# Pairwise dot products: pairs packed inside each partition behind a VectorE transpose, stores issued by ScalarE

## What was changed

A unit is now 32 tiles, and there are two PSUM slots. VectorE transposes 32x32 blocks (feature by tile) from PSUM into `turned`, so that a partition holds all 1,024 products of one sample. ScalarE then copies 31 runs of 16, with a step of 33, which are the sample's 496 pairs, into `packed`. A group is 14 units and is one store, issued by ScalarE; the last two units are a store of their own. SyncE issues loads alone, of 4 MB each (two new units), in a ring of four, the last one in four parts.

```diff
-TILES_PER_UNIT = 16
+TILES_PER_UNIT = 32
-SLOTS = 4
+SLOTS = 2
+RUNS = FEATS - 1
+RUN = FEATS // 2
+DIAGONAL = FEATS + 1
-UNITS_PER_LOAD = 3
+UNITS_PER_LOAD = 2
 LOAD_RING = 4
-UNITS_PER_GROUP = 18
+UNITS_PER_GROUP = 14
 # TensorE, ahead of a unit
-for n in range(COPIERS):
-    pe.wait_ge(copied[n], units + 1)
+pe.wait_ge(squares_turned, (turn * PE_TURN + b * UNITS_PER_LOAD + unit + 1) * MEMBERS)
 # VectorE
-copy_all(dve, nc.vector.tensor_copy, 0)
+with dve.Fori(0, UNITS // SLOTS) as turn:
+    for slot in range(SLOTS):
+        dve.wait_ge(dots_ready, turn * SLOTS + slot + 1)
+        for m in range(MEMBERS):
+            dve.wait_ge(pairs_packed, (turn * SLOTS + slot) * MEMBERS + m + 1)
+            squares = gram[:, slot, :].rearrange("p (t m j) -> p m j t", m=MEMBERS, j=FEATS)[:, m]
+            rows = turned[:, m, :].rearrange("p (j i) -> p j i", i=FEATS)
+            nc.vector.transpose(rows, squares).then_inc(squares_turned, 1)
 # ScalarE
-copy_all(act, nc.scalar.copy, 1, store_whole)
+def pack(units, place):
+    for m in range(MEMBERS):
+        act.wait_ge(squares_turned, (units + SLOTS) * MEMBERS + m + 1)
+        for s in range(m, SAMPLES_PER_TILE, MEMBERS):
+            rows = slice(s * FEATS, (s + 1) * FEATS)
+            after = turned[rows, m, 1:1 + RUNS * DIAGONAL].rearrange("p (j c) -> p j c", c=DIAGONAL)
+            to = place(rows).rearrange("p (j c) -> p j c", c=RUN)
+            done = nc.scalar.copy(to, after[:, :, 0:RUN])
+        done.then_inc(pairs_packed, 1)
+def store_group(units, buffer, group_out):
+    for n in range(UNITS_PER_GROUP):
+        pack(units + n, lambda rows: packed[rows, buffer, n, :])
+    wait_packed(units + UNITS_PER_GROUP)
+    rows = packed[:, buffer, :, :].rearrange("p n c -> p (n c)")
+    act.dma_start(group_out, rows).then_inc(stored[buffer], 16)
+with act.Fori(0, GROUP_TURNS) as turn:
+    for buffer in range(PACKS):
+        act.wait_ge(stored[buffer], turn * 16 + 16)
+        ...
+        store_group(units, buffer, group_out)
+...
+for n in range(LAST_UNITS):
+    pack(UNITS - LAST_UNITS + n, lambda rows: last[rows, n, :])
+wait_packed(UNITS)
+act.dma_start(last_out, last[:, :, :].rearrange("p n c -> p (n c)")).then_inc(last_stored, 16)
 # SyncE
 for n in range(LOADS):
+    b = n % LOAD_RING
+    read = (n - LOAD_RING + 1) * UNITS_PER_LOAD
     if read > 0:
         sp.wait_ge(dots_ready, read)
+    if n < LOADS - 1:
+        sp.dma_start(x[:, b, :], x_dram[n]).then_inc(x_loaded[b], 16)
+    ...
-    for q in ORDER[behind:behind + STORES_PER_LOAD]:
-        ...
```

More of the change, by code:

```diff
@@ L95, in _, with dots @@
         def _(pe):
-            def dots(b, units):
-                for n in range(COPIERS):
-                    pe.wait_ge(copied[n], units + 1)
+            def dots(b, unit, turn):
+                slot = unit % SLOTS
+                pe.wait_ge(squares_turned, (turn * PE_TURN + b * UNITS_PER_LOAD + unit + 1) * MEMBERS)
                 for t in range(TILES_PER_UNIT):
+                    part, other = divmod(unit * TILES_PER_UNIT + t, TILES_PER_PART)
+                    if b == LOAD_RING - 1 and part > 0 and other == 0:
+                        pe.wait_ge(later_loaded[part - 1], turn * 16 + 16)
@@ L101, in dots @@
                     for half in range(TILE_COLS // PAIR_COLS):
[L102 to L168, removed]
@@ L170, in wait_copied @@
-        def wait_copied(eng, units):
-            for n in range(COPIERS):
-                eng.wait_ge(copied[n], units + SLOTS)
+                        first = unit * UNIT_COLS + t * TILE_COLS + half * PAIR_COLS
+                        cols = slice(first, first + PAIR_COLS)
+                        own = gram[half * PAIR_COLS:(half + 1) * PAIR_COLS, slot, t * PAIR_COLS:(t + 1) * PAIR_COLS]
+                        done = nc.tensor.matmul(own, x[:, b, cols], x[:, b, cols], start=True, stop=True)
@@ L175, in _ @@
+                done.then_inc(dots_ready, 1)
+            with pe.Fori(0, LOADS // LOAD_RING) as turn:
+                for b in range(LOAD_RING):
+                    pe.wait_ge(x_loaded[b], turn * 16 + 16)
+                    for unit in range(UNITS_PER_LOAD):
+                        dots(b, unit, turn)
         @block.vector
         def _(dve):
-            copy_all(dve, nc.vector.tensor_copy, 0)
+            dve.sem_inc(squares_turned, SLOTS * MEMBERS)
+            with dve.Fori(0, UNITS // SLOTS) as turn:
[6 more added lines that the diff above has]
+                        nc.vector.transpose(rows, squares).then_inc(squares_turned, 1)
@@ L179, in _ @@
         @block.scalar
         def _(act):
-            def store_whole(n):
-                wait_copied(act, UNITS - WHOLE_UNITS + n + 1)
-                act.dma_start(whole_out[n], whole[:, n, :, :]).then_inc(whole_stored[n], 16)
-            copy_all(act, nc.scalar.copy, 1, store_whole)
+            def pack(units, place):
[7 more added lines that the diff above has]
+                    done.then_inc(pairs_packed, 1)
@@ new lines, in wait_packed @@
+            def wait_packed(units):
+                act.wait_ge(pairs_packed, (units + 1) * MEMBERS)
+            def store_group(units, buffer, group_out):
[4 more added lines that the diff above has]
+                act.dma_start(group_out, rows).then_inc(stored[buffer], 16)
+            act.sem_inc(pairs_packed, MEMBERS)
@@ new lines, in _ @@
+            for b in range(PACKS):
+                act.sem_inc(stored[b], 16)
+            with act.Fori(0, GROUP_TURNS) as turn:
+                for buffer in range(PACKS):
+                    act.wait_ge(stored[buffer], turn * 16 + 16)
+                    units = turn * GROUP_TURN + buffer * UNITS_PER_GROUP
+                    group_out = out[bass.ds(turn * PACKS + buffer, 1)].rearrange("g p c -> p (g c)")
+                    store_group(units, buffer, group_out)
+            act.wait_ge(stored[0], GROUP_TURNS * 16 + 16)
@@ L187, in _ @@
+            store_group(GROUP_TURNS * GROUP_TURN, 0, out[GROUPS - 1])
+            for n in range(LAST_UNITS):
+                pack(UNITS - LAST_UNITS + n, lambda rows: last[rows, n, :])
+            wait_packed(UNITS)
+            act.dma_start(last_out, last[:, :, :].rearrange("p n c -> p (n c)")).then_inc(last_stored, 16)
         @block.sync
         def _(sp):
-            def load_single(u):
-                sp.dma_start(x[:, RING - SINGLES + u, :], first_x[u]).then_inc(single_loaded[u], 16)
@@ L193, in load @@
[L193 to L198, removed]
-                size = ROWS * WINDOWS[q] * tiles
-                to = out[bass.ds(first * TILE_SIZE + ROWS * sum(WINDOWS[:q]) * tiles, size)]
-                windows = packed[q:PARTITIONS:FOURS, buffer, (SHARED * q + 1) * tiles:(SHARED * q + 1 + WINDOWS[q]) * tiles]
-                sp.dma_start(to.rearrange("(p c) -> p c", p=ROWS), windows).then_inc(stored[buffer], 16)
@@ L204, in _ @@
-            for u in range(SINGLES):
-                load_single(u)
             for n in range(LOADS):
-                read = SINGLES + (n - LOAD_RING + 1) * UNITS_PER_LOAD
+                b = n % LOAD_RING
+                read = (n - LOAD_RING + 1) * UNITS_PER_LOAD
                 if read > 0:
                     sp.wait_ge(dots_ready, read)
-                part = n % LOAD_RING
-                if n < LOADS - PARTED_LOADS:
-                    load(n, slice(0, UNITS_PER_LOAD), x_loaded[part])
-                    for later in later_loaded.get(part, []):
-                        sp.sem_inc(later, 16)
-                else:
-                    for u in range(UNITS_PER_LOAD):
-                        load(n, slice(u, u + 1), later_loaded[part][u - 1] if u else x_loaded[part])
-                group, other = divmod(read - 1 - FIRST_UNITS, UNITS_PER_GROUP)
-                if group >= 0:
-                    if other == 0:
-                        wait_copied(sp, FIRST_UNITS + group * UNITS_PER_GROUP)
-                    behind = other // UNITS_PER_LOAD * STORES_PER_LOAD
-                    for q in ORDER[behind:behind + STORES_PER_LOAD]:
-                        if group == 0:
-                            store(0, FIRST_TILES, 1, q)
-                        else:
-                            store(FIRST_TILES + (group - 1) * TILES_PER_GROUP, TILES_PER_GROUP, (group - 1) % PACKS, q)
@@ L231, in _ @@
-            wait_copied(sp, LAST_START)
-            for q in ORDER:
-                store((LAST_START - UNITS_PER_GROUP) * TILES_PER_UNIT, TILES_PER_GROUP, 0, q)
-            wait_copied(sp, LAST_START + LAST_UNITS)
-            for q in ORDER:
-                store(LAST_START * TILES_PER_UNIT, LAST_TILES, 1, q)
-            sp.wait_ge(stored[1], (GROUP_TURNS + 2) * FOURS * 16)
-            sp.wait_ge(stored[0], (GROUP_TURNS + 1) * FOURS * 16)
-            for n in range(WHOLE_UNITS):
-                sp.wait_ge(whole_stored[n], 16)
+                if n < LOADS - 1:
+                    sp.dma_start(x[:, b, :], x_dram[n]).then_inc(x_loaded[b], 16)
+                    if b == LOAD_RING - 1:
```

(60 more changed lines are left out.)

58 lines of the change are left out of this document (21 added, 37 removed).

## The program it belongs to

```python
# r_x: (16384, 32, 128) float32
dot = jnp.einsum('bnd,bmd->bnm', x, x)     # 32x32 products of each sample
iu, ju = jnp.triu_indices(32, k=1)
flat = dot[:, iu, ju]                      # the 496 pairs i < j of each sample
return flat
```

## Where the time went without the edit

| what | value |
|---|---|
| time, median of 3 | 720.49 us |
| the profiled execution: time, span | 720.71 us, 718.9 us |
| busy: TensorE, VectorE, ScalarE | 543.4, 482.9, 405.6 us |
| bytes moved, mean rate | 304.81 MB, 424 GB/s |
| chain that ended last: DMA, TensorE | 69%, 26% |

### Its profile

The page is one execution under the profiler, slowest core; times in us unless marked ns, Lnnn a source line. Parts: engine busy times, 40 slices in busy tenths (PEclk is TensorE's granted clock), DMA queues, the critical chain, the costliest instruction groups (busy, mean ns, idle before and its releaser), DMA issues.

```text
span 718.9 us, 36129 instructions
## 1 busy us (share of the span) xinstructions
PE 543.4 (76%) x16384; PEld 534.5 (74%) x16384; DVE 482.9 (67%) x1016; ACT 405.6 (56%) x1017; POOL 0.2 (0%) x4
## 2 busy tenths in 40 slices
PE   5669987887787787677877876976777778777784
PEld 5669977887787787677877876976777778777784
DVE  3458976676666686575875776766856657668664
ACT  3447765565555565564665565655646546556554
POOL 0000000000000000000000000000000000000000
PEclk9889998999999999998999899999999999999998
DMA  9999999999999999999999999999999999999996
GB/s 385 419 425 423 428 436 428 432 432 427 432 432 427 431 432 430 432 432 428 433 429 432 432 431 434 430 427 434 430 431 432 434 428 429 433 431 430 431 422 238
DMA packets 17682, 304.81 MB, mean 424 GB/s; under 512 B 3456, under 2 KB 3456, under 8 KB 4096
## 3 DMA queue, kind: packets, MB, share of 16 engines
q1 hardware_dynamic: 17088, 303.54, 98.8%
q10 hardware_dynamic: 576, 1.05, 0.4%
HBM read 268.44 MB, written 36.14 MB: 424 GB/s over the span
## 4 chain that ended last, share of the span: by engine, by line
DMA 69%; PE 26%; issue 2%; DVE 1%; SPq 0%; DVEq 0%
DMA x<-later_x 69%; PE gram L104 26%; DVE packed L131 1%; DVE packed L133 0%; SPq L190 0%; DVEq L70 0%; DVE whole L131 0%; DVEq L138 0%
## 5 line engine op out<-in xcount | busy, mean ns | idle before, releaser
L104 PE MATMUL gram<-x 128*64 128x64 f32 x16384 | 543.4, 233 | 166.3 <-DMA x<-later_x 141.8
L104 PEld LDWEIGHTS gram<-x 128*64 128x64 f32 x16384 | 534.5, 149 | 175.1 <-issue 123.7
L131 DVE COPY packed<-gram 32x512 f32<-32x512 f32 x504 | 343.3, 681 | 227.0 <-PE gram L104 166.9
L131 ACT COPY packed<-gram 32x512 f32<-32x512 f32 x504 | 291.2, 578 | 302.2 <-PE gram L104 241.8
L133 DVE COPY packed<-gram 32x192 f32<-32x192 f32 x504 | 170.1, 338 | 0.0
L133 ACT COPY packed<-gram 32x192 f32<-32x192 f32 x504 | 154.4, 306 | 0.0
L131 DVE COPY whole<-gram 32x512 f32<-32x512 f32 x8 | 5.4, 681 | 1.3 <-PE gram L104 1.2
L131 ACT COPY whole<-gram 32x512 f32<-32x512 f32 x8 | 4.6, 578 | 2.4 <-PE gram L104 2.4
L131 ACT ACT_TABLE_LOAD x1 | 1.3, 1283 | 0.8 <-PEq L249 0.8
L249 POOL MEMSET const-bfloat16-1.0<- 128x1 bf16 x1 | 0.1, 103 | 0.0
L249 POOL MEMSET const-uint8-127<- 128x1 uint8 x1 | 0.1, 102 | 0.0
## 6 DMA issues: line engine op xcount, KB each, us to landing
x<-later_x SPq DMA_DIRECT2D x82, 3072.0 KB, 26.2
dots<-packed SPq DMA_DIRECT2D x52, 342.0 KB, 23.7
dots<-packed SPq DMA_DIRECT2D x52, 270.0 KB, 26.7
x<-later_x SPq DMA_DIRECT2D x6, 1024.0 KB, 25.1
x<-first_x SPq DMA_DIRECT2D x4, 1024.0 KB, 7.8
whole_dots<-whole ACTq DMA_DIRECT2D x4, 256.0 KB, 8.6
dots<-packed SPq DMA_DIRECT2D x4, 228.0 KB, 16.2
dots<-packed SPq DMA_DIRECT2D x4, 180.0 KB, 16.6
```

Of the source, the lines that this page charges most:

```text
L104: last = nc.tensor.matmul(own, x[:, b, cols], x[:, b, cols], start=True, stop=True)
L131: done = copy(to[:, 0:FOURS, :, :], dots)
```

## On the chip

The kernel now needs 18.8% more time.

The changed kernel takes 856.54 us against 720.09 us in the same comparison, a ratio of 1.1881 with a 95% interval of 1.1857 to 1.1905. That is 136 us slower, where 710.5 us was forecast. These are lines of the page of the changed kernel: busy time of the engines, granted clock and rate in 40 slices, the DMA queues, the chain that ended last, and the costliest groups.

A forecast was written before the change was run, and what follows sets the result against it. Transfers were taken as the bound: 700.4 us at 430 GB/s, plus 2.5 us lost at the start and 5 to 9 at the end, given as a 707 to 711 us span; with 1.8 us more, 710.5 us, range 705 to 717.

The forecast's parts named there:

- The step that failed: DMA engines: transfers, busy at a share of 1.00, stay the bound; 301.2 MB at 430 GB/s take 700.4 us.
- The strongest rival: VectorE: 32-bit transpose out of PSUM takes about 3 us, making VectorE the bound at about 775 us; slower overall 0.06.
- The packing of 496 columns: ScalarE: four copies of 496 take 2.2 us a unit, off the path against 5.4 us of transfers.
- The terms that held: DMA transfers: stores fall from 36.14 to 32.51 MB, saving 8.4 us at 430 GB/s.
- The sum: Whole kernel: 700.4 us of transfers plus losses at both ends, 2.5 and 5 to 9 us, given as span 707 to 711.
- the tail: Kernel's end: finishes 14 to 18 us behind the last load, near 693 us, a loss of 5 to 9 us.

## Afterwards

### Why the prediction was wrong

**The main cause.** The changed kernel is slow because TensorE waits for its own instructions. Its loop's body grew from 768 matmul records, with as many weight loads, to 1,024, no longer stayed in the engine, and was fetched again in each of 16 turns: 158 instruction packets of 16 KB where the kernel before has 8, and 255.4 us of TensorE's idle time put down to "issue", time in which the profile shows nothing that it waited for. The 103 stops stand where the loop jumps back or a new piece of code begins, and each ends 1.0 to 2.4 us after an instruction packet. With the body cut to 768 records by one load less in the ring, and every other part of the change kept, the kernel took 716.97 us with 8 packets and 10.9 us of issue. With the kernel before merely unrolled threefold in that one loop, it took 838.28 us with 140 packets. And with the changed kernel's ring of four kept, but its body cut to 832 records by leaving out 19% of the products, it took 709.76 us with 6 packets and 6.5 us of issue.

**The step that failed: that transfers would go on to set the pace.** The prediction took TensorE's 486.5 busy us of 630 in the kernel before as a sign of spare room and priced its work at 4.1 us a unit, as if its instructions came for nothing. It asked what the larger unit does to PSUM, to VectorE and to ScalarE, but not what it does to the length of the loop, though the diff shows that: 12 units of 32 matmuls became 8 units of 64. In place of the 700.4 us of transfers at 430 GB/s the run showed a chain of 67% TensorE and 27% issue, and transfers at 352 GB/s that waited for TensorE.

**The fetch is dear because of the transfers beside it.** With 60 of the 64 loads left out and the same 158 packets, the issue time was 89.7 us and not 255.4; of that, 66.3 us were the 15 jumps back to the loop's start, and the rest fell while a store or one of the first loads was under way. The Trainium skill, "Runtime: NRT & Kernel Launch", section "Instruction fetch mechanics", says that the sequencer fetches its code by a DMA queue of its own in blocks of 16 KiB (256 instructions). The trace agrees: packets of 16.4 KB, and stops some 128 matmul records, 256 instructions with their weight loads, apart. The same section of the Trainium skill calls the cost of crossing such a boundary "mostly hidden". With little other traffic the trace agrees: from 817.8 to 845.2 us, as the last loads ended, seven packets came in without a stop. With the DMA engines full it was not so, and the measurement decides: about a hundred stops of 2.5 us on average (255.4 us in 103).

**A second, smaller loss: the clock.** The mean granted clock was 0.858 of full speed, and 0.907 in the version with the shorter body. A piece of 128 matmul records took 3.95 us in a stretch at 1.00, the upper of the two levels, 2.4 GHz, and 5.50 us in one at a mean of 0.69. 2,870 of the 16,384 records began at the lower level, against 1,862 in the shorter version, 53.7 ns from start to start instead of 29.7, which makes about 24 us by estimate. TensorE was busy for 576.7 us where the shorter version took 538.6 us for the same matmuls. So of the span of 855.0 us against 715.5 us, 38 us are busy time, some 24 of them the clock's, and about 101 us more idle time: the stops replaced time that TensorE otherwise spent waiting for loads. The clock is not the cause: the kernel before with its loop unrolled lost its 118 us at a mean of 0.906.

**The strongest rival was the wrong one.** The prediction feared a transpose of 3 us. It took 1,228 ns, the 1.2 us estimated from VectorE's two copies in the kernel before. The packing of 496 columns takes 627 ns, not some 550, 2.5 us a unit, which mattered nowhere: VectorE and ScalarE stand idle for over 60% of the span.

**The terms that held.** Writes fell to 32.51 MB, and with the code kept short the transfers ran at 430 GB/s from 60 to 690 us, as forecast. With its code kept short, by the ring of three loads, the change is worth 0.4%: 716.97 us against 719.79 us of the kernel before. The sum was also added up 1 us short: its terms, 700.4, 2.5 and 5 to 9 us, make a span of 708 to 712 us, not 707 to 711.

**The term that was too small even there: the tail.** The prediction had the last loads land near 693 us, TensorE end some 7 us later, and the whole end lose 5 to 9 us. In the version with the shorter body the last-but-one load landed only at 692 us, and TensorE then had four units left and ended 15.2 us later; the last full store left at 703.78 us, after some 9 us in which the DMA engines were nearly idle. From 690 us on, 6.2 MB took 25.5 us, by estimate 11 us more than at 430 GB/s.

### What to carry to other kernels

Before a unit is made larger, count the instructions in each engine's loop body, with a weight load for each matmul; each 32-bit matmul here counted as two records and two weight loads. Look at the page's row of instruction packets: if it grows with the turns of the loop, the code doesn't stay, and idle time put down to issue, at even distances of instructions rather than at unit boundaries, is its mark. In a kernel bound by DMA such fetches meet the very traffic that it lives on, so that a loop with fewer units per turn can be worth more than a better layout: here some 140 us against 3.

### What was unexpected in the hardware

The store of code holds less here than its stated size. The same page and section of the Trainium skill give TensorE 128 KiB, 2,048 instructions, which would be eight blocks. Tiles of each unit were left out to shorten the loop's body, and the stops in the traces show that a turn begins some 94 records before a block's end. A body that by this count ends in its ninth block (31 tiles a unit, 992 records) or in its eighth (30 tiles, 960 records) was refetched in every turn, 142 packets each; one that ends in its seventh (26 tiles, 832 records; and the 768 of the version with the shorter body) was fetched once, 6 and 8 packets in all. Where between 832 and 960 records the edge lies was not measured.

The same section of the Trainium skill says that a taken branch whose target isn't in the current window of two pages forces a fetch of the target page. In the changed kernel the traces agree: a stop at each of the 15 jumps back, 88.2 us in all, and 66.3 us without most of the loads. But loops of seven blocks were not fetched again over 16 and 21 turns, and the measurement decides.
